# Distance attention divided at the end with products made ahead, its mask fill on GpSimd, a drain moved ahead of the gates, and a head norm by two heads

**Profile.** One profiled execution on the slowest core, in us unless ns is written; L12 is line 12 of the kernel. 1 busy time (PEld: TensorE's weight loads), 2 busy tenths in 40 slices (PEclk: granted clock), 3 DMA queues, 4 the chain that ended last, 5 costly groups with the idle time before them and its releaser, 6 DMA issues.

```text
span 747.8 us, 11941 instructions
## 1 busy us (share of the span) xinstructions
PE 657.0 (88%) x4626; PEld 461.1 (62%) x4626; DVE 475.6 (64%) x1362; ACT 290.5 (39%) x531; POOL 133.0 (18%) x145
## 2 busy tenths in 40 slices
PE   4679989899876789489999996897799999999997
PEld 2677767575643455355656663566477667766766
DVE  5456778517689756646787658936892585584632
ACT  1347767434022066333212331632532443344341
POOL 4300001005042100101000001310350044042510
PEclk9758999999978889779999997999799999999999
DMA  4640004040000000400011001200000300200000
GB/s 132 161 92 2 1 2 159 18 209 1 0 1 0 1 0 1 168 1 1 1 42 43 2 1 65 77 2 1 1 1 1 113 1 18 97 1 1 2 15 14
DMA packets 12008, 27.07 MB, mean 36 GB/s; under 512 B 816, under 2 KB 10288, under 8 KB 10800
## 3 DMA queue, kind: packets, MB, share of 16 engines
q1 hardware_dynamic: 11808, 26.17, 10.9%
q10 hardware_dynamic: 144, 0.13, 0.1%
HBM read 19.38 MB, written 0.52 MB: 27 GB/s over the span
## 4 chain that ended last, share of the span: by engine, by line
PE 74%; DVE 16%; ACT 3%; issue 2%; POOL 1%; DMA 1%; SPq 1%; DVEq 0%; ACTq 0%
PE bank L879 74%; DVE V L1340 3%; POOL RS L608 1%; DVE arena L1821 1%; DVE st L1333 1%; DVE arena L1923 1%; DVE W_scratch L1966 1%; DMA er<-W_scratch 1%; DVE base L1984 1%; ACT hidden L716 1%; DVE X L1428 1%; DMA X<-x_dram 0%; ACT XT L716 0%; SPq L528 0%; DVE XN L1635 0%
## 5 line engine op out<-in xcount | busy, mean ns | idle before, releaser
L716 ACT ACTIVATE hidden<-bank,small 128x512 f32<-128x512 f32 x154 | 105.6, 687 | 127.6 <-PE bank L879 127.5
L879 PE MATMUL bank<-arena 128*128 128x512 f32 (+1 forms) x288 | 123.2, 569 | 3.1 <-issue 1.4
L879 PEld LDWEIGHTS bank<-arena,hidden 128*128 128x128 f32 x1024 | 117.9, 192 | 10.4 <-issue 9.3
L879 PE MATMUL bank<-arena,hidden 128*128 128x128 f32 x1024 | 118.5, 275 | 0.0
L608 POOL TENSOR_TENSOR RS<-VE,mhalf 128x4 f32<-128x4 f32 (+1 forms) x20 | 24.0, 1200 | 505.1 <-DVE VE L1631 259.0
L879 PE MATMUL bank<-XT,W_scratch 128*128 128x512 f32 x200 | 99.0, 633 | 0.0
L1966 DVE SCALAR_TENSOR_TENSOR W_scratch<-bank,comb,W_scratch 128x128 f32<-128x128 f32 x128 | 36.0, 344 | 76.5 <-PE bank L879 76.3
L879 PEld LDWEIGHTS bank<-arena 128*128 128x128 f32 (+1 forms) x288 | 49.8, 185 | 53.3 <-issue 48.2
L879 PEld LDWEIGHTS bank<-W_scratch,hidden 128*128 128x128 f32 x560 | 66.6, 192 | 19.1 <-issue 11.8
L879 PE MATMUL bank<-W_scratch,hidden 128*128 128x128 f32 x560 | 69.3, 277 | 5.9 <-DVE hidden L1806 2.9
L879 PEld LDWEIGHTS bank<-XT,W_scratch 128*128 128x128 f32 x200 | 37.5, 202 | 37.7 <-issue 33.0
(11 more groups left out here) (242 smaller groups left out, 983.6 us busy)
## 6 DMA issues: line engine op xcount, KB each, us to landing
arena<-w_dram SPq DMA_DIRECT2D x4, 2048.0 KB, 7.9
W_scratch<-w_dram SPq DMA_DIRECT2D x1, 3072.0 KB, 10.0
q<-hidden SPq DMA_DIRECT2D x12, 128.0 KB
W_scratch<-w_dram SPq DMA_DIRECT2D x1, 1536.0 KB, 6.1
k<-W_scratch SPq DMA_DIRECT2D x12, 128.0 KB
q<-W_scratch SPq DMA_DIRECT2D x12, 128.0 KB
W_scratch<-w_dram SPq DMA_DIRECT2D x1, 1344.0 KB, 9.0
small<-small_dram SPq DMA_DIRECT2D x1, 1319.5 KB, 15.1
```

The lines of the kernel that those rows point to most:

```text
L716: act.activation(dst, src, func, **kw).then_inc(act_drained, 1)
L879: return pe.matmul(dst, lhsT, rhs, start=start, stop=stop, is_transpose=turn or None, skip_group_check=True)
```

**Old kernel.**

| quantity | value |
|---|---|
| median of three runs | 750.49 us |
| profiled execution, its own time | 749.63 us |
| its span | 747.8 us |
| TensorE matmuls busy | 657.0 us (88%) |
| VectorE busy | 475.6 us (64%) |
| ScalarE busy | 290.5 us (39%) |
| GpSimd busy | 133.0 us (18%) |
| granted TensorE clock, mean | 0.929 |
| chain that ended last: PE / DVE / ACT | 74% / 16% / 3% |

**Computes.**

```python
def _L1_xattn_ref(q, k, v):
    ...
    scores = jnp.einsum('bsqd,bskd->bsqk', qh, kh) / math.sqrt(hd)
    if CAUSAL:
        mask = jnp.tril(jnp.ones((NHEADS, NHEADS), dtype=bool))
        scores = jnp.where(mask, scores, jnp.asarray(NEG_INF, scores.dtype))
    attn = jax.nn.softmax(scores, axis=-1)
    out = jnp.einsum('bsqk,bskd->bsqd', attn, vh)
    return out.reshape(B, S, D)
...
def _L2_xattn_ref(q, k, v, igate_kernel, igate_bias, fgate_kernel, fgate_bias, rms_scale):
    ...
        log_f = jax.nn.log_sigmoid(fg)
    ...
    h = jax.vmap(jax.vmap(_mlstm_head))(qh, kh, vh, ig, fg)
    var = jnp.mean(jnp.square(h.astype(jnp.float32)), axis=-1, keepdims=True)
    h = (h * jax.lax.rsqrt(var + 1e-06)).astype(h.dtype) * (1.0 + rms_scale)
```

**Modification.**

- The fill of `sc1` with the mask value moves from VectorE to GpSimd, ahead of GpSimd's own products.
- The division of the distance softmax is no longer done on `sc1`. The products are made from the undivided exponentials, and the bank is multiplied by the reciprocal sum into `own`, which then goes to the residual. In the second half the sum and the reciprocal stand behind the products.
- In the first half a new step `pre` ahead of the end of `ffn0.1` makes the first seven products.
- `ffn1.1: hx` (transposes, and their drain on ScalarE) stands ahead of `att2.0: flog g0 g1 g3`.
- The squares, their sum and the power of `att2`'s head norm are made for two heads at a time (new step `ma` for the first two), and `m3 m4` of the first half stand ahead of `g1` of the second.

```diff
 ORDER = """
...
-ffn0.0: tail att1.0: scores ffn0.1: body2 att1.0: body1 body2 tail ffn1.0: hx ...
+ffn0.0: tail att1.0: scores pre ffn0.1: body2 att1.0: body1 body2 tail ffn1.0: hx ...
...
-... att1.1: body2 tail att2.0: hx hg flog g0 g1 g3 ffn1.1: hx att2.0: g4 ffn1.1: hl t0 t1 t2 u0 u1
+... att1.1: body2 tail att2.0: hx hg ffn1.1: hx att2.0: flog g0 g1 g3 g4 ffn1.1: hl t0 t1 t2 u0 u1
...
-out0 mv0 val0g1 val1g1 out1 mv1 m0 m1 m2 att2.1: hx hg flog g0 g1 att2.0: m3 att2.1: g3 att2.0: m4 att2.1: g4 g5 em
-cols rows0 rows1 att2.0: m5 n0 n1 n2 n3 ...
+out0 mv0 ma val0g1 val1g1 out1 mv1 m0 m1 m2 att2.1: hx hg flog g0 att2.0: m3 m4 att2.1: g1 g3 g4 g5 em cols rows0
+rows1 att2.0: m5 n0 n1 n2 n3 ...
...
@@ gpsimd
                     if part in ("scores", "x0"):
                         pool.wait_ge(ctx_loaded, 32)
                         pool.wait_ge(norm_done[hf], NORM["att1"])
+                        pool.memset(sc1_of[hf], NEG).then_inc(scores_set, 1)
...
-                if (part, name) == ("m2", "att2"):
-                    rsqrt(T * MH)
+                if name == "att2" and part in ("ma", "m2"):
+                    cols_ = slice(2 * T * (part == "m2"), 2 * T * (1 + (part == "m2")))
+                    pool.wait_ge(var_ready, seen(var_ready))
+                    pool.tensor_tensor(RM[:, cols_], VM[:, cols_], mhalf[:, 0:2 * T], ALU.pow).then_inc(head_rstd, 1)
@@ vector
                 if distances[0] == 0:
-                    settle(dve.memset(sc1, NEG))
+                    dve.wait_ge(scores_set, hf + 1)
...
+            def mlstm_squares(stage, g):
+
+                hs = slice(2 * g, 2 * g + 2)
+                w = 2 * T
                 if stage == 0:
-                    last = dve.tensor_tensor(msq, mout, mout, ALU.mult)
+                    last = dve.tensor_tensor(msq[:, :, hs, :], mout[:, :, hs, :], mout[:, :, hs, :], ALU.mult)
                 elif stage == 1:
                     begin()
-                    last = dve.tensor_reduce(n_, msq, AX, ALU.add)
-                elif stage == 2:
+                    last = dve.tensor_reduce(VM[:, w * g:w * (g + 1)].rearrange("p (t h) -> p t h", t=T), msq[:, :, hs, :],
+                                             AX, ALU.add)
+                else:
                     begin()
-                    dve.tensor_scalar(VE[:, 0:T * MH], flat_n, 1.0 / MD, 1e-6, ALU.mult, ALU.add).then_inc(var_ready, 1)
+                    dve.tensor_scalar(VM[:, w * g:w * (g + 1)], VM[:, w * g:w * (g + 1)], 1.0 / MD, 1e-6,
+                                      ALU.mult, ALU.add).then_inc(var_ready, 1)
                     last = dve.tensor_scalar(rms1[:, :], sm("rms"), 1.0, None, ALU.add)
...
                 if stage == 3:
                     begin()
-                    dve.wait_ge(rstd_ready, seen(rstd_ready))
-                    last = dve.tensor_tensor(mout, mout, bc(RS[:, 0:T * MH].rearrange("p (t h) -> p t h", t=T),
-                                                            [P, T, MH, MD], 3), ALU.mult)
+                    for g in range(2):
+                        dve.wait_ge(head_rstd, seen(head_rstd))
+                        last = dve.tensor_tensor(mout[:, :, 2 * g:2 * g + 2, :], mout[:, :, 2 * g:2 * g + 2, :],
+                                                 bc(RM[:, 2 * T * g:2 * T * (g + 1)].rearrange("p (t h) -> p t h", t=T),
+                                                    [P, T, 2, MD], 3), ALU.mult)
...
-                if part == "scores" and hf == 0 or part == "soft":
+                if part in ("pre", "soft"):
                     dve.wait_ge(expd1, seen(expd1))
+                if part == "pre":
+
+                    dve.wait_ge(act_filled, turns["ffn0", 1, "a", "masked", 1].filled)
+                    weighted(hf, range(len(prod1)))
+                if name == "att1" and part == "body1":
+                    weighted(hf, range(len(prod1), H))
+                if name == "att1" and (part == "pre" or part == "body2" and hf):
                     settle(dve.tensor_reduce(mx, sc1, AX, ALU.add))
                     settle(dve.reciprocal(mx, mx))
-                    settle(dve.tensor_tensor(sc1, sc1, bc(mx, [P, T, H, H], 3), ALU.mult))
-                if name == "att1" and part == "body1":
-                    weighted(hf, range(H))
                 if name == "att1" and part == "body2":
                     turn = at["s", "out"]
                     dve.wait_ge(score_filled, turn.filled)
-                    residual(name, hf, BANK[turn.bank].rearrange("p (t d) -> p t d", t=T)).then_inc(score_drained, 1)
+                    dve.tensor_tensor(own[:, :, :].rearrange("p t (h e) -> p t h e", e=HD),
+                                      BANK[turn.bank].rearrange("p (t h e) -> p t h e", t=T, e=HD),
+                                      bc(mx, [P, T, H, HD], 3), ALU.mult).then_inc(score_drained, 1)
                     dve.wait_ge(score_drained, turn.drained)
+                    settle(residual(name, hf, own))
```

More of the change, by code:

```diff
@@ L67 @@
 att0.0: head body1 body2 tail att0.1: body2 ffn0.0: head body1 att0.1: tail ffn0.1: head ffn0.0: body2 ffn0.1: body1
-ffn0.0: tail att1.0: scores ffn0.1: body2 att1.0: body1 body2 tail ffn1.0: hx ffn0.1: tail att1.1: x0 ffn1.0: hl t0
-t1 att1.1: x1 x2 x3 s0 x4 ffn1.0: u0 t2 u1 y0 att1.1: s1 x5 s2 x6 s3 x7 s4 x8 ffn1.0: u2 y1 u3 y2 u4 att1.1: s5 x9
-s6 x10 s7 x11 s8 x12 s9 x13 s10 x14 s11 x15 ffn1.0: y3 u5 att1.1: s12 s13 s14 ffn1.0: y4 u6 att1.1: s15 scores
+ffn0.0: tail att1.0: scores pre ffn0.1: body2 att1.0: body1 body2 tail ffn1.0: hx ffn0.1: tail att1.1: x0 ffn1.0: hl
@@ L71 @@
+t0 t1 att1.1: x1 x2 x3 s0 x4 ffn1.0: u0 t2 u1 y0 att1.1: s1 x5 s2 x6 s3 x7 s4 x8 ffn1.0: u2 y1 u3 y2 u4 att1.1: s5
+x9 s6 x10 s7 x11 s8 x12 s9 x13 s10 x14 s11 x15 ffn1.0: y3 u5 att1.1: s12 s13 s14 ffn1.0: y4 u6 att1.1: s15 scores
 ffn1.0: y5 y6 att1.1: soft v0 v1 v2 v3 v4 ffn1.0: last n0 att1.1: v5 ffn1.0: n1 att1.1: v6 v7 v8 v9 v10 v11 v12 v13
-v14 v15 ffn1.0: n2 n3 att1.1: body2 tail att2.0: hx hg flog g0 g1 g3 ffn1.1: hx att2.0: g4 ffn1.1: hl t0 t1 t2 u0 u1
+v14 v15 ffn1.0: n2 n3 att1.1: body2 tail att2.0: hx hg ffn1.1: hx att2.0: flog g0 g1 g3 g4 ffn1.1: hl t0 t1 t2 u0 u1
@@ L73 @@
 att2.0: g5 ffn1.1: y0 u2 att2.0: em ffn1.1: y1 u3 att2.0: cols rows0 ffn1.1: y2 u4 y3 u5 att2.0: rows1 sc0g0 ffn1.1:
 y4 u6 att2.0: sc1g0 rows2 ffn1.1: y5 y6 last n0 n1 n2 att2.0: val0g0 rows3 val1g0 sc0g1 sc1g1 ffn1.1: n3 att2.0:
-out0 mv0 val0g1 val1g1 out1 mv1 m0 m1 m2 att2.1: hx hg flog g0 g1 att2.0: m3 att2.1: g3 att2.0: m4 att2.1: g4 g5 em
-cols rows0 rows1 att2.0: m5 n0 n1 n2 n3 ffn2.0: hx att2.1: sc0g0 sc1g0 rows2 val0g0 ffn2.0: hl t0 t1 att2.1: rows3
-val1g0 sc0g1 sc1g1 out0 mv0 val0g1 val1g1 ffn2.0: u0 t2 att2.1: out1 mv1 m0 ffn2.0: u1 u2 u3 t3 att2.1: m1 ffn2.0:
@@ new lines @@
+rows1 att2.0: m5 n0 n1 n2 n3 ffn2.0: hx att2.1: sc0g0 sc1g0 rows2 val0g0 ffn2.0: hl t0 t1 att2.1: rows3 val1g0 sc0g1
+sc1g1 out0 mv0 ma val0g1 val1g1 ffn2.0: u0 t2 att2.1: out1 mv1 m0 ffn2.0: u1 u2 u3 t3 att2.1: m1 ffn2.0: y0 att2.1:
+m2 m3 ffn2.0: u4 u5 att2.1: m4 ffn2.0: y1 u6 u7 att2.1: m5 ffn2.0: y2 att2.1: n0 n1 n2 ffn2.0: u8 att2.1: n3 ffn2.0:
+u9 y3 u10 ffn2.1: hx ffn2.0: u11 y4 u12 ffn2.1: hl t0 ffn2.0: u13 y5 att3.0: k ffn2.0: u14 u15 y6 ffn2.1: t1 ffn2.0:
+y7 last n0 n1 n2 ffn2.1: u0 t2 ffn2.0: n3 ffn2.1: u1 u2 u3 t3 att3.0: hx ffn2.1: y0 u4 att3.0: hq v hg ffn2.1: u5 y1
@@ new lines @@
+u6 u7 y2 att3.0: gate vc ffn2.1: u8 u9 att3.0: off0 diag0 diag1 ffn2.1: y3 att3.0: off1 diag2 ffn2.1: u10 att3.0:
+diag3 ret0 off2 diag4 diag5 ret1 ffn2.1: u11 att3.0: tok0 off3 diag6 diag7 ret2 ffn2.1: y4 att3.0: off4 diag8 diag9
+ret3 ffn2.1: u12 u13 att3.0: tok1 off5 diag10 diag11 ret4 ffn2.1: y5 u14 att3.0: off6 diag12 diag13 ret5 ffn2.1: u15
+att3.0: tok2 off7 diag14 diag15 ffn2.1: y6 att3.0: ret6 ret7 tok3 rn3 rn4 rn5 rn6 rn7 ffn2.1: y7 last n0 n1 att3.0:
+px ffn2.1: n2 att3.0: pl p0 ffn2.1: n3 att3.0: p1 p2 p3 p4 att3.1: hx k att3.0: p5 p6 moe0.0: xe0 att3.1: hq v
@@ new lines @@
+moe0.0: head h00 h01 lg att3.1: hg moe0.0: wt h02 h03 h10 h11 xe2 h12 att3.1: gate vc off0 diag0 diag1 off1 diag2
+moe0.0: h13 zc xe3 y0 h20 h21 att3.1: diag3 moe0.0: h22 att3.1: ret0 off2 diag4 diag5 moe0.0: h23 y1 h30 att3.1:
+ret1 moe0.0: h31 h32 h33 att3.1: tok0 off3 diag6 diag7 ret2 moe0.0: y2 bias att3.1: off4 diag8 diag9 ret3 tok1 off5
+diag10 diag11 ret4 off6 diag12 moe0.0: y3 last att3.1: diag13 ret5 tok2 off7 diag14 diag15 ret6 moe0.0: tail att3.1:
+ret7 tok3 rn3 rn4 rn5 rn6 rn7 moe1.0: head lg att3.1: px pl p0 p1 p2 p3 p4 moe1.0: wt h00 h01 h02 h03 h10 h11
@@ new lines @@
+att3.1: p5 moe1.0: h12 att3.1: p6 moe1.0: h13 moe0.1: head lg moe1.0: bias y0 y1 moe0.1: wt moe1.0: xe2 moe0.1: h00
+h01 h02 h03 h10 h11 moe1.0: xe3 moe0.1: xe2 h12 h13 zc xe3 y0 h20 h21 h22 h23 y1 h30 h31 h32 h33 y2 bias y3 moe1.0:
+h20 h21 moe0.1: last tail moe1.0: h22 h23 h30 h31 moe1.1: head lg moe1.0: h32 moe1.1: wt moe1.0: h33 y2 y3 last
```

(32 more changed lines are left out.)

**Outcome.** New time over old: 0.9947, so faster.

The changed kernel takes 745.49 us (median; 742.91 to 748.98), the kernel before, timed beside it, 750.34 us (747.38 to 751.78). The ratio is 0.9947, 95% interval 0.9929 to 0.9966: 0.5% faster, about 4 us by the ratio and 4.85 us between the medians. In the profiled executions the spans are 747.8 and 743.6 us. Timed once more (the last experiment), the changed kernel took 745.02 against 749.60 us, ratio 0.9936 (0.9915 to 0.9958).

A forecast was written before the change was run, and what follows sets the result against it. TensorE was taken to bound most of the kernel, but VectorE's chain to end last at the touched seams. Terms -0.9 - 0.9 - 0.5 - 2.0 - 1.4 = -5.7 us, 5.2 kept: 745.3 us, range 742.3 to 748.3.

The forecast's parts named there:

- First half, products made ahead and divided late: First half's distance attention: TensorE begins products about 1.7 us sooner, late division adds 0.75 before the residual; net -0.9 us.
- Fill on GpSimd: Second half of the distance attention: the fill, 0.91 us on VectorE's path, goes to GpSimd; -0.9 us.
- Second half divided late: Second half's distance attention: TensorE's wait shrinks by 3.0 us, but 2.5 returns after the last product; net -0.5 us.
- strongest way to slower: Before the normalised halves TensorE idles longer, its granted clock falls further, following blocks slow, giving 753 us; slower 0.04.
- The drain ahead of the gates: Ahead of the gates: ScalarE's copy to XT starts about 2.2 us earlier, TensorE's 29 us block too; -2.0 us.
- Head norm by two heads: Between the scans: two multiplications of 0.69 us move into the wait for ScalarE's logarithm; -1.4 us.

The follow-up runs named there:

- the last experiment: The changed kernel itself timed again with no edit, against the kernel before: 745.02 against 749.60 us, ratio 0.9936.

**Why the prediction was right, and where it was not.**

The time was forecast at 745.3 us and measured at 745.49, 4.85 us below the kernel before (4 by the ratio) where 5.2 was forecast. The direction and the place were right. Of the five terms, those of the first half and of the head norm came out near their sizes, the fill's at about two thirds, the second half's at nothing, and the drain's at half or less. The stretch that the change touches gave only 3.58 of the 5.2 us, so it is partly luck that the total came within 0.2 us of the forecast.

**The main cause.** TensorE waits less at seams where VectorE's chain ended last: the stretch from 169.8 to 327.5 us of the profiled execution shrank from 157.64 to 154.06 us, and TensorE's time without a matmul in it from 34.81 to 31.58, while everything around it changed little (590.2 and 589.5 us). Most of it is two of the five parts: 1.25 us up to the end of the first half's distance attention, whose products are now made ahead, and 1.45 us at the second half's gate rows, where the head norm by two heads left VectorE's chain. With only these two parts in place both gains were the same (1.24 and 1.46 us), and the stretch took 154.74 us.

**First half, products made ahead and divided late: forecast -0.9, measured -1.25.** TensorE starts its products at the end of the feed-forward; the 1.73 us wait is gone, and the late division gives 0.7 us back. With none of the products made ahead the wait of 1.73 us returned and this part took 1.98 us longer. VectorE's idle time held the seven products but for 1.0 us by which the feed-forward's residual came later, and no wait of TensorE came of that.

**Fill on GpSimd: forecast -0.9, measured -0.56.** With the fill back on VectorE the time from the first half's residual to the second half's row maxima was 32.20 us, as before (32.22), against 31.66 with it on GpSimd. The 0.91 us left VectorE, but GpSimd's own products now ran beside one more of VectorE's small routing operations: a 128x144 addition that took 0.31 us took 1.05. The Trainium skill ("SBUF — State Buffer", "SBUF: two separate sides") says that VectorE operations with two SBUF inputs and GpSimd operations that read SBUF exclude each other from a shared port pair for a whole instruction; the rows agree, 0.31 against 1.05 us. In the first half the fill made the scores 0.9 us late and cost nothing: the first half's distance attention ended after 32.84 us with the fill on either engine.

**Second half divided late: forecast -0.5, measured about zero.** The mechanism was as forecast: 3.10 us gained at the first product, 3.16 lost by the residual, since sum, reciprocal and division follow the last product on a VectorE that ends last. They took 2.56 us there, where 2.5 was forecast; the other 0.60 us are the first products, which ran in 5.14 us instead of 4.54 at a granted clock of 0.50 instead of 0.58. With this half divided first again the touched stretch was 154.12 us against 154.06. The sum also had no term for what the prediction itself named as the strongest way to slower: TensorE finishes early and idles 4.0 us instead of 1.5 ahead of the next normalised tokens. That did happen, and it was small: with the drain ahead, the time from the residual to the first down-projection was 14.74 us with this half divided first and 14.95 to 15.21 in four traces with it divided late.

**The drain ahead of the gates: forecast -2.0, measured -0.35 between the two traces and -0.8 to -1.3 alone.** This is the step that failed. The prediction took TensorE's whole following block to start earlier with ScalarE's copy of the transposed tokens. The logits did start 1.77 us earlier, but the first down-projection needs the gated product, and that stood in the queues of ScalarE and VectorE behind the gate logarithm and its scans: 1.42 us came back, nearly all as a new wait of 1.34 us for that product. With all gate steps placed behind the first up-projections that wait was gone (13.68 us from the residual to the down-projection, not 15.21); but VectorE then copied the first down-projection's result only behind the scans, TensorE waited 4.80 us for that copy, and the kernel took 751.7 us. With the drain alone put back the time from the residual to the down-projection grew from 15.21 to 16.49 us; in kernels that divide the second half first it was 15.56 and 15.77 us with the drain behind and 14.74 with it ahead (the fill differed too, but it stands before this part). So the drain earns 0.8 to 1.3 us with or without the late division, and the 0.35 between the two traces is less because what the late division's longer idle costs is in it as well.

**Head norm by two heads: forecast -1.4, measured -1.45.** TensorE's wait for the gate rows fell from 7.8 to 6.3 us, since VectorE's two multiplications moved into its wait for ScalarE's logarithm. The power for eight columns took 1.64 us on GpSimd where the one for sixteen took 2.90; the last one ended at 306.62 us, and the multiplications, from 306.35, show no wait for it. With the norm whole again the wait was 7.8 us, and the time up to the gate rows 7.74 us as before.

**The clock.** The prediction named it only as the way to slower, and read 0.81 to 0.91 as the clock of the stretches with idle ahead of normalised tokens, where that of 204 to 220 us was 0.68. As a whole it did not fall: the mean granted clock was 0.933 in the profiled execution against 0.929. The difference lies in the touched stretch (0.88 against 0.86); ahead of and behind it both kernels had 0.89 and 0.97. Among executions with a mean clock of 0.933 the changed kernel is 2.5 us faster, by the ratio of all 4 us; as the mean includes the touched stretch, what the clock adds by itself is not settled between the two. A variant can also lose its whole gain to the clock: with the two main parts alone the touched stretch was 2.90 us shorter, yet the median was 750.92 us against 749.60, and in its trace the matmuls right behind, the same as in the changed kernel, ran at 0.83 instead of 1.00. What decides in which stretch the clock falls was not settled.

**What to carry to other kernels.**

Work moved behind a loop is free only if its engine does not end last there: a division taken out ahead of sixteen products gained 3.1 us and cost 3.2 at their end. When an operation is moved ahead in the list of one engine, follow the next consumer through every queue it needs; here an early drain met the same gate steps again one operation later. And at seams where TensorE idles for some microseconds, judge a change of half a per cent by the events next to each edit, where they are not made at the low clock: those repeated within 0.03 us here, the length of the whole stretch moved by some tenths with the clock, and medians of nearly equal kernels differed by 6 us (745.0 and 750.9) with stretches only 0.7 us apart.

**What the runs showed of the hardware that was not expected.**

- The mean granted clock of an execution ranged from 0.926 to 0.937 for the changed kernel and from 0.924 to 0.933 for the one before; from 0.933 to 0.924 the kernel before went from 747.6 to 752.1 us. The Trainium skill ("TensorE: Matmul & The Clock Gate", "What's actually happening") says that the gate's observation runs freely and does not restart with a kernel, so that the same matmuls meet it differently from run to run; the spread within one kernel agrees, and so do two traces of the changed kernel, where the clock from 290 to 305 us was 1.00 and 0.81.
- Yet each kernel had a preferred value: 0.933 in 9 of the changed kernel's 19 timed executions, at most 0.926 in 11 of 12 with the two parts alone, although these two kernels have the same code outside a 155 us stretch.
- The clock also fell in the middle of matmul work: with the two parts alone it was at 0.50 from 337 to 340 us, while TensorE was busy all the time from 336 on.
- After an idle of 4.4 us the first three products still ran at the low clock or mostly so (5.14 us for what took 2.65 at 1.00), as after 7.5 us (4.54 us in the kernel before, 4.96 and 5.14 in two other kernels): shortening the wait did not save the slow matmuls behind it.
